# Attention scores of layer 0 on four row tiles of TensorE's array, with a new order of each turn

## The edit

Each group of 32 channels (two heads) becomes a row tile of the array of its own. A row tile multiplies its 32 rows of the queries with a block-diagonal matrix of two heads (128 columns) and writes to its own PSUM bank, so a tile of tokens has 2 x 3 x 4 = 24 score matmuls of 32 rows and 128 columns. The scores take four banks instead of two; the transposed probabilities use the third and fourth of these in turn, with waits on the copies and on the clips. The block-diagonal keys of all four batches are built ahead of the loop by VectorE, and GpSimd's share of them goes. The normalised tile is transposed one turn later (AHEAD 9 becomes 10). The order of calls in the turns of ScalarE, VectorE and TensorE changes.

```diff
-        bkh, bkl = (sbuf(f"blockk_{h}", [P, 2, KC, 8 * KV], F32R) for h in ("hi", "lo"))
+        ROW_TILES, ROWS_OF = P // (HP * D0), HP * D0
+        bkh, bkl = (sbuf(f"blockk_{h}", [P, B, KC, HP * KV], F32R) for h in ("hi", "lo"))
+        odd = sbuf("head_in_pair", [P, HP])
...
-        ps_s0, ps_s1, ps_p0, ps_p1 = bank("ps_scores0"), bank("ps_scores1"), bank("ps_pt0"), bank("ps_pt1")
+        ps_s = bank("ps_scores", ROW_TILES)
...
-        ps_s, ps_p = (ps_s0, ps_s1), (ps_p0, ps_p1)
+        ps_p = (ps_s[:, 2], ps_s[:, 3])
...
-        FIRST, LAST, AHEAD = -5, TILES + 8, 9
+        FIRST, LAST, AHEAD = -5, TILES + 8, 10
...
# GpSimd
-                    if 0 <= i < TILES - TPB:
-                        next_block(i)
...
# ScalarE's turn
                     if has(i - 1):
                         exponential(i - 1)
+                    if has(i - 6):
+                        xn_copy(i - 6)
+                    if has(i + 4) and i + 4 > 0:
+                        x_high(i + 4)
                     if has(i - 5):
                         normed_next(i - 5)
...
-                    if has(i - 5):
-                        xn_copy(i - 5)
-                    if has(i + 4) and i + 4 > 0:
-                        x_high(i + 4)
...
# VectorE: clip, and its turn
                     for g in range(KC):
-                        dve.tensor_scalar(sc[:, t % NS, g * 512:(g + 1) * 512], ps_s[g][:], CLAMP, -CLAMP, ALU.min, ALU.max).then_inc(clipd, 1)
+                        dve.tensor_scalar(sc[:, t % NS, g * 512:(g + 1) * 512].rearrange("p (w n) -> p w n", w=ROW_TILES),
+                                          ps_s[:, :, g * P:(g + 1) * P], CLAMP, -CLAMP, ALU.min, ALU.max).then_inc(clipd, 1)
...
                 for i in range(0, LAST):
+                    if has(i + 3):
+                        x_low(i + 3)
                     if has(i - 5):
                         residual(i - 5)
                         stats_next(i - 5)
-                    if i % 2 and has(i + 1):
-                        q_low((i + 1) // 2)
-                    if has(i + 3):
-                        x_low(i + 3)
                     if has(i - 7):
                         logits(i - 7)
                     if has(i):
@@
                         o_low(i - 4)
                     if has(i - 3):
                         normalise(i - 3)
+                    if i % 2 and has(i + 1):
+                        q_low((i + 1) // 2)
                     if has(i):
                         maxima(i)
...
# TensorE
                 def scores(t):
...
-                    if t >= 1:
+                    if t == 0:
+                        pe.wait_ge(blocked, 4)
+                        pe.wait_ge(vdone, HP * B)
+                    else:
                         pe.wait_ge(clipd, KC * t)
+                    if t >= 3:
+                        pe.wait_ge(ptd, 2 * (t - 2))
                     for g in range(KC):
-                        for n, (l, r) in enumerate(split3(qh[:, u % 2, g, ts], ql[:, u % 2, g, ts], bkh[:, b % 2, g, :], bkl[:, b % 2, g, :])):
-                            mm = nc.tensor.matmul(ps_s[g][:], l, r, start=(n == 0), stop=(n == PASSES - 1))
+                        for n in range(PASSES):
+                            for w in range(ROW_TILES):
+                                rows_of = slice(w * ROWS_OF, (w + 1) * ROWS_OF)
+                                l, r = split3(qh[rows_of, u % 2, g, ts], ql[rows_of, u % 2, g, ts], bkh[rows_of, b, g, :], bkl[rows_of, b, g, :])[n]
+                                mm = nc.tensor.matmul(ps_s[:, w, g * P:(g + 1) * P], l, r, start=(n == 0), stop=(n == PASSES - 1), tile_position=(w * ROWS_OF, 0))
                     mm.then_inc(s_ready, 1)

                 def transpose_probs(t):
                     pe.wait_ge(expd, t + 1)
+                    pe.wait_ge(clipd, KC * min(t + 3, TILES))
...
                 for i in range(-3, LAST):
                     if has(i - 3):
                         transpose_probs(i - 3)
-                    if has(i):
-                        scores(i)
                     if has(i - 4):
                         transpose_o(i - 4)
-                    if has(i - 3):
-                        values_of(i - 3)
-                    if has(i - 4):
-                        outputs(i - 4)
+                    if has(i - 7):
+                        route_logits(i - 7)
                     if has(i + 4) or has(i + 4 - AHEAD):
                         transpose_tokens(i + 4)
...
+                    if has(i):
+                        scores(i)
+                    if has(i - 3):
+                        values_of(i - 3)
+                    if has(i - 4):
+                        outputs(i - 4)
                     if i % 2 == 0 and has(i + 2):
                         queries((i + 2) // 2)
...
-                    if has(i - 6):
-                        route_logits(i - 6)
```

More of the change, by code:

```diff
@@ L139, in sem, with bank @@
             return used[-1]
-        def bank(name):
-            return ctx.enter_context(nc.psum_tensor(f"a0_{name}", [P, 512], F32))
+        def bank(name, *n):
+            return ctx.enter_context(nc.psum_tensor(f"a0_{name}", [P, *n, 512], F32))
         free = [shared]
@@ L224, in heads, with keys_twice, blocks, own_head @@
             return a.rearrange("p (h k) -> p h k", k=KV)
[L226 to L233, removed]
+        def keys_twice(a, g):
+            return a[:, g, :].rearrange("p (b o k) -> p b o k", o=1, k=KV).broadcast_to([P, B, HP, KV])
+        def blocks(a, g):
+            return a[:, :, g, :].rearrange("p b (h k) -> p b h k", k=KV)
+        def own_head():
+            return odd[:].rearrange("p (a h o) -> p a h o", a=1, o=1).broadcast_to([P, B, HP, KV])
         def value_cols(h):
@@ L288, in centre @@
                     pool.tensor_tensor(xres[:, t, :], xres[:, t, :], bos[:], ALU.add).then_inc(xbias, 1)
[L290 to L297, removed]
                 def low_part(hi, lo, done, n):
@@ L401, in probs @@
                         act.wait_ge(pt_ready, 2 * t + g + 1)
-                        act.copy(pt[:, g * 512:(g + 1) * 512], ps_p[g][:]).then_inc(ptd, 1)
+                        act.copy(pt[:, g * 512:(g + 1) * 512], ps_p[g]).then_inc(ptd, 1)
                 def o_high(t):
@@ L449, in _ @@
                         wo_high()
-                    if i == 0:
+                    if i == -1:
                         values(2)
@@ L576, in _ @@
                 guarded(bqs[:], c("bq"), KC).then_inc(guard, 1)
+                dve.tensor_reduce(odd[:], c("mask").rearrange("p (w h) -> p h w", h=HP), AX.X, ALU.add).then_inc(guard, 1)
+                dve.wait_ge(guard, 4)
                 dve.wait_ge(khi, 1)
                 for g in range(KC):
-                    dve.tensor_tensor(block_heads(bkh, 0, g), batch_keys(kgh, 0, g).bitcast(F32), over_keys(c("mask")), ALU.mult).then_inc(blocked, 1)
+                    dve.tensor_tensor(blocks(bkh, g), keys_twice(kgh, g).bitcast(F32), own_head(), ALU.mult).then_inc(blocked, 1)
                 dve.tensor_tensor(kgl[:], kg[:], kgh[:].bitcast(F32), ALU.subtract).then_inc(klo, 1)
@@ L583, in _ @@
                 for g in range(KC):
-                    dve.tensor_tensor(block_heads(bkl, 0, g), batch_keys(kgl, 0, g).bitcast(F32), over_keys(c("mask")), ALU.mult).then_inc(blocked, 1)
+                    dve.tensor_tensor(blocks(bkl, g), keys_twice(kgl, g).bitcast(F32), own_head(), ALU.mult).then_inc(blocked, 1)
                 x_low(2)
@@ L673, in scores @@
                     pe.wait_ge(qlo, KC * (u + 1))
-                    pe.wait_ge(blocked, 4 * (b + 1))
-                    if t >= 1:
+                    if t == 0:
+                        pe.wait_ge(blocked, 4)
+                        pe.wait_ge(vdone, HP * B)
+                    else:
                         pe.wait_ge(clipd, KC * t)
+                    if t >= 3:
+                        pe.wait_ge(ptd, 2 * (t - 2))
                     for g in range(KC):
-                        for n, (l, r) in enumerate(split3(qh[:, u % 2, g, ts], ql[:, u % 2, g, ts], bkh[:, b % 2, g, :], bkl[:, b % 2, g, :])):
-                            mm = nc.tensor.matmul(ps_s[g][:], l, r, start=(n == 0), stop=(n == PASSES - 1))
+                        for n in range(PASSES):
[3 more added lines that the diff above has]
+                                mm = nc.tensor.matmul(ps_s[:, w, g * P:(g + 1) * P], l, r, start=(n == 0), stop=(n == PASSES - 1), tile_position=(w * ROWS_OF, 0))
                     mm.then_inc(s_ready, 1)
@@ L683, in transpose_probs @@
                     pe.wait_ge(expd, t + 1)
+                    pe.wait_ge(clipd, KC * min(t + 3, TILES))
                     if t >= 1:
                         pe.wait_ge(ptd, 2 * t)
-                    else:
-                        pe.wait_ge(vdone, HP * B)
                     for j in range(PAIRS):
@@ L729, in _ @@
                 transpose_tokens(0)
-                keep_warm(nc, ps_p0[:], warm[:], 8)
```

(11 more changed lines are left out.)

## The program it belongs to

```python
# _L0_xattn_ref: 4 x 512 queries of 256 channels, 64 keys per batch, 16 heads of 16
q = (query @ Wq + bq).reshape(B, Nq, H, D).transpose(0, 2, 1, 3)
k = (key_value @ Wk + bk).reshape(B, Nkv, H, D).transpose(0, 2, 1, 3)
v = (key_value @ Wv + bv).reshape(B, Nkv, H, D).transpose(0, 2, 1, 3)
attn = jnp.einsum('bhqd,bhkd->bhqk', q, k) * scale
attn = jnp.clip(attn, -CLAMP, CLAMP)
attn = jax.nn.softmax(attn, axis=-1)
x = jnp.einsum('bhqk,bhkd->bqhd', attn, v).reshape(B, Nq, Cq)
return x @ Wo + bo
# then
x = x + jnp.tanh(g_xattn[0]) * _L0_xattn_ref(_layernorm(x), ctx_768, ...)
logits = _layernorm(x) @ Wg.T + bg        # router of the eight experts
```

## The kernel as it stood

| what | value |
|---|---|
| time, median of 3 (lowest to highest) | 528.96 us (525.89 to 535.3) |
| profiled execution: time, span | 529.57 us, 527.6 us |
| its mean granted TensorE clock | 0.916 |
| TensorE busy | 450.8 us, 85% of the span |
| VectorE busy | 334.5 us, 63% |
| ScalarE busy | 276.0 us, 52% |
| GpSimd busy | 296.3 us, 56% |

### One profiled run, no edit

The page is one execution under the profiler, slowest core; times in us unless marked ns, Lnnn a source line. Parts: engine busy times, 40 slices in busy tenths (PEclk is TensorE's granted clock), DMA queues, the critical chain, the costliest instruction groups (busy, mean ns, idle before and its releaser), DMA issues. The chain is left out here.

```text
span 527.6 us, 8433 instructions
## 1 busy us (share of the span) xinstructions
PE 450.8 (85%) x2606; PEld 375.8 (71%) x2607; DVE 334.5 (63%) x802; ACT 276.0 (52%) x593; POOL 296.3 (56%) x300
## 2 busy tenths in 40 slices
PE   6288999999969979999999797359999999847885
PEld 4276999998956638888888676249877799734543
DVE  4746888887338704444444357568999998751764
ACT  2146787777455344555666455144554455413872
POOL 3316888869550113566666177268898787723210
PEclk9588999999578899999999979679999999986998
DMA  9990000000002032333334253000000000000112
GB/s 263 323 256 1 11 21 22 21 21 22 20 31 80 17 84 82 109 101 99 102 107 101 69 160 109 21 21 20 21 11 21 12 1 1 2 20 0 40 41 80
DMA packets 27587, 33.55 MB, mean 64 GB/s; under 512 B 3040, under 2 KB 22944, under 8 KB 27552
## 3 DMA queue, kind: packets, MB, share of 16 engines
q1 hardware_dynamic: 21984, 21.57, 12.9%
q0 software_dynamic: 3456, 9.44, 6.4%
q10 hardware_dynamic: 2112, 2.10, 1.3%
HBM read 23.66 MB, written 9.44 MB: 63 GB/s over the span
## 5 line engine op out<-in xcount | busy, mean ns | idle before, releaser
L1045 POOL DMA_INDIRECT ffn_gathered_tile<-normed_tokens,ffn_token_of_slot x38 | 36.5, 961 | 47.6 <-PE moe_ps_xt L1060 47.3
L1150 DVE TENSOR_TENSOR moe_at_lo<-moe_ps_at,moe_at_hi 128x256 fp32r<-128x256 f32 x40 | 17.0, 424 | 46.5 <-ACT moe_at_hi L1122 46.5
L287 POOL TENSOR_TENSOR a_scores<-a_scores,a_score_max 128x1024 f32<-128x1024 f32 x16 | 30.5, 1906 | 27.6 <-DVE a_score_max L525 27.5
L1404 PE MATMUL att_ps_y<-a_b_hi,att_pt_hi 128*128 128x256 f32 x128 | 36.9, 288 | 3.5 <-DVE att_pt_lo L1498 3.4
L1441 POOL TENSOR_TENSOR att_scores<-att_scores,att_recip 128x1024 f32<-128x1024 f32 x16 | 30.4, 1901 | 16.3 <-DVE att_recip L1492 16.3
L1094 PE MATMUL moe_ps_h<-ffn_w_hi,moe_xt_hi 128*128 x80 | 38.3, 479 | 0.8 <-DVE moe_xt_lo L1146 0.8
L1132 ACT COPY moe_expert_tile<-moe_ps_y 128x256 f32<-128x256 f32 x40 | 14.9, 372 | 41.4 <-PE moe_ps_y L1106 41.4
L1404 PE MATMUL att_ps_y<-a_b_lo,att_pt_hi 128*128 128x256 f32 x128 | 36.1, 282 | 0.0
L1404 PE MATMUL att_ps_y<-a_b_hi,att_pt_lo 128*128 128x256 f32 x128 | 36.0, 281 | 0.0
L1445 POOL TENSOR_TENSOR att_scores<-att_scores,att_score_max 128x1024 f32<-128x1024 f32 x16 | 32.2, 2014 | 5.2 <-DVE att_score_max L1502 5.2
L700 PEld LDWEIGHTS a_ps_o<-a_blockv,a_pt 128*128 128x128 f32 x256 | 31.6, 201 | 2.7 <-ACT a_pt L402 2.7
(11 more groups left out here) (273 smaller groups left out, 1503.0 us busy)
## 6 DMA issues: line engine op xcount, KB each, us to landing
expert_out<-moe_expert_tile SPq DMA_DIRECT2D x40, 128.0 KB, 1.7
ffn_w_lo<-in_w SPq DMA_DIRECT2D x8, 512.0 KB
xres<-in_x ACTq DMA_DIRECT2D x4, 512.0 KB, 8.4
ffn_w_lo<-in_w SPq DMA_DIRECT2D x8, 256.0 KB
normed_tokens<-a_xn SPq DMA_DIRECT2D x16, 128.0 KB, 1.7
out<-xres SPq DMA_DIRECT2D x8, 256.0 KB, 2.2
foldk_wide<-in_wqt SPq DMA_DIRECT2D x2, 512.0 KB, 3.9
foldv_wide<-in_wo SPq DMA_DIRECT2D x2, 512.0 KB, 4.0
```

Of the source, the lines that this page charges most:

```text
L287: pool.tensor_tensor(heads(sc[:, p, :]), heads(sc[:, p, :]), wide(mx[:, t % 2, :], KV), ALU.subtract).then_inc(cent, 1)
L1045: pool.indirect_dma_start(xg[:, j % 2, :], None, xn_dram, bass.IndirectOffsetOnAxis(ap=token[:, j:j + 1], axis=0)).then_inc(x_in[j % 2], 16)
L1404: mm = nc.tensor.matmul(ps_y[:, 0, 0:C], l, r, start=(n == 0), stop=(n == PAIRS * PASSES - 1))
```

## Forecast, written ahead of the run

The prediction took TensorE's matmuls to set the attention loop's pace; about 0.5 us saved by shorter scores and 0.5 us returned by waits per turn net to nothing within 2 us, giving 529 us, range 520 to 539.

## Measured

Slower: a run takes 4.7% more time than it did.

The changed kernel takes 554.31 us (median of 10 runs, 549.71 to 565.5), the kernel before 530.1 us (median of 10, 524.36 to 535.3). The ratio is 1.0473, with a 95% interval of 1.0416 to 1.0529: slower. A few disturbed runs, those near 565 us among them, are left out of the ratio.

What follows compares the result with a forecast made beforehand.

Steps and rivals of the forecast that it cites:

- The score step falls from 1.48 to about 1.0 us, 0.5 us less per turn: TensorE's score matmuls in the attention loop: 24 row-tiled ones, partly overlapping, save 0.5 us per turn, 8 us in 16 turns.
- A wait of 0.2 to 0.3 us for the copies out of the shared banks: Ahead of the scores: ScalarE's two copies end 1.81 us after the transposes began, work between fills about 1.6 us.
- Another 0.2 us is exposed ahead of the output matmuls: Between scores and output matmuls: the head outputs' transposes, about 0.2 us, leave that gap, exposing another 0.2 us of waiting.
- the queries' low part: VectorE's work in the loop: said to move into the turn without query matmuls, where VectorE has least room; no size given.
- The sum: Per turn of the attention loop: about 0.5 us saved and 0.5 us returned, a net of nothing within 2 us.
- The strongest way to end slower: Score step: row tiles don't overlap, 2.5 us instead of 1.48 plus 0.5 us of waits; 24 us more, 553 us.
- The later transposes of normalised tiles leave the tail's chain as it was: At the tail: transposing normalised tiles later leaves its chain of dependences unchanged; no time was added for it.

## Looking back

### Why the prediction was wrong

The forecast was 529 us with no real change: about 0.5 us saved and 0.5 us returned in each turn. The kernel took 554.31 us against 530.1.

**Main cause.** The new order of TensorE's turn puts the transposes of the head outputs and of the tokens ahead of the scores, and there they wait for VectorE's residual: in the even turns (those that also compute queries) TensorE stands idle for 1.8 us, and in the turns behind these gaps its granted clock is at half for about 7 us (0.52 from 109.00 to 116.05). The loop grew by 21.4 us. Filling the gap with matmuls of zeros, with the wait unchanged, gave back 15.4 us of them in the profiled executions (the medians fell by 10.5 us, from 554.31 to 543.8 us). That share is the clock's. The other 6 us are the waits, less what the row tiles saved. The split is rough: at full clock a pair of turns takes 14.44 us (8.87 and 5.57) against 13.08 before (7.25 and 5.83), which over six pairs makes about 8 us, an estimate, and leaves 13 us to the clock.

The order alone costs nearly as much without the clock. With the new order and the old full-array scores the kernel took 550.77 us and its loop ended 15.5 us later than before, with a wait of 1.61 us in even turns and a mean clock in the loop of 0.92 against 0.91 before, and a pair of turns took 15.29 us. The row tiles took 0.85 us of a pair back, and the falls of the clock used that up.

**"The score step falls from 1.48 to about 1.0 us, 0.5 us less per turn": the overlap was sized too low, the saving came near by chance.** The four row tiles overlap fully and the step takes 0.82 us, 0.66 us less. But in the same order at full clock a turn became only about 0.4 us shorter (14.44 us a pair with row tiles, 15.29 without). Inside the step, the six groups start 0.11 us apart, and about 0.15 us more goes before the value matmuls begin. Ahead of the step, the first scores start 0.32 us behind the last token transposes (107.87 to 108.19), where full-array scores start 0.14 us behind them (108.48 to 108.62 with the new order alone). The Trainium skill, "TensorEngine Tiling (Array Packing)", section "Tiling Modes", says that changing the tiling mode drains the engine; the trace agrees as far as both delays stand at a change of mode.

**"A wait of 0.2 to 0.3 us for the copies out of the shared banks": mostly absent with the new order.** The profile shows it ahead of three of the sixteen score steps (0.89, 0.44 and 0.27 us). The work put ahead of the scores was priced at 1.6 us and fills about 2 us. With the old order kept, the same wait was 0.87 to 1.02 us a turn at full clock; it is this that the new order hides.

**"Another 0.2 us is exposed ahead of the output matmuls": there, at 0.11 us, but the long wait stood elsewhere.** The output matmuls start 1.81 us behind the value matmuls instead of 1.70. The step that failed is that this was taken for all that VectorE's work would cost. I followed that work only from the clip to the low part of the head outputs. The wait of 1.8 us came at the transposes of the head outputs, which moved ahead of the scores. They and the token transposes write banks that VectorE's residual and its low part of the token still read, and VectorE reaches these only behind clip, normalisation, the queries' low part (0.79 us from its start to that of the next operation) and maxima: 5.17 us from the clip's start. Added to TensorE's 2.27 us up to the next clip, that is a loop of 7.44 us. I had named the queries' low part without a price, and wrongly as moving into another turn: it stays in VectorE's odd turn and moves from ahead of the clip to behind it, into this loop.

**The sum had no term for the clock: the second step that failed.** The kernel before ran at 1.00 from 48 to 128 us, so I priced every matmul at that level. In the profiled executions this was the larger part of what the loop grew (13 to 15 of 21.4 us).

**"The strongest way to end slower": its number came near, its mechanism was false.** 553 us was worked out for row tiles that don't overlap, at 2.5 us a score step. They do overlap, at 0.82 us. The nearness is chance.

**"The later transposes of normalised tiles leave the tail's chain as it was": held.** From the last probability transposes to the next stage it is 15.29 us (165.04 to 180.33) against 15.46 (143.44 to 158.90).

The two halves of the change can't be had alone either: with the new order and no row tiles it was 550.77 us, with row tiles and the old order 554.47 us. With VectorE's turn alone put back it was 552.51 us, the waits having moved to the token transposes.

What stays open is the exact condition for the fall of the clock. With full-array score matmuls it fell in one of four even turns with a gap of 1.6 us, with row-tiled ones in every even turn of the changed kernel with a gap of 1.8 us; but row tiles with gaps of 0.77 to 1.02 us ran at 0.50 in one part of a loop and at 1.00 in another. ScalarE's new order was not tried by itself.

### What to carry to other kernels

Before a step is moved ahead in one engine's turn, follow what it waits for through the other engine's turn, from the last hand-over to the next one, and add up both halves: a step that moves from behind the shared product to ahead of it can close a loop that had slack. Where an engine is busy from end to end, a shorter instruction is worth its time only if what stands next is ready; and in such a loop a wait is not priced at its own length, as the matmuls behind it may run at half clock. To tell the two apart, fill the gap with harmless matmuls: what comes back is the clock's, and what stays is, roughly, the wait's.

### What the runs showed of the hardware

- Four 32-row matmuls of 128 columns, on four row tiles and into four banks, start as a group every 0.11 us, about as often as one full 128-row matmul of 128 columns (eight transposes in 0.83 us) or of 34 (sixteen value matmuls in 1.70 us).
- At the change from full-array to row-tiled matmuls 0.18 us more went by than without one (0.32 against 0.14 us from the token transposes to the first scores), and about 0.1 us at the change back.
- In the kernel with row tiles a gap of 1.8 us in a loop otherwise full of matmuls was followed 2 us later by about 7 us at 1.2 GHz, though TensorE was busy in all of these 7 us. With full-array scores a gap of 1.6 us was followed by such a fall in one turn of four. With 1.98 us of added matmuls in each even turn the kernel with row tiles became 10.5 us faster. The Trainium skill, "TensorE: Matmul & The Clock Gate", Part 1, describes a monitor that takes the clock to half when the engine has been idle and gives it back after sustained activity; the trace agrees in direction, and it shows that a mostly busy engine can lose the clock too.
- Matmuls of zeros did hold the clock: 1.00 in the even turns from 80.85 and from 95.29 us, where the changed kernel had 0.72 to 0.73. They did not do so everywhere: the even turn from 110.23 us still ran at 0.88.
